# Sequence-numbered buffers, softmax denominators in the residual add, a second order of steps 4 to 9, first statistics first, two output projections inside the last attention

**Profile.** The page is one execution under the profiler, slowest core; times in us unless marked ns, Lnnn a source line. Parts: engine busy times, 40 slices in busy tenths (PEclk is TensorE's granted clock), DMA queues, the critical chain, the costliest instruction groups (busy, mean ns, idle before and its releaser), DMA issues.

```text
span 1518.5 us, 29770 instructions
## 1 busy us (share of the span) xinstructions
PE 1285.2 (85%) x10740; PEld 1111.1 (73%) x10740; DVE 1274.9 (84%) x2807; ACT 894.8 (59%) x1918; POOL 1294.0 (85%) x638
## 2 busy tenths in 40 slices
PE   2455969899897989899898989989798989989996
PEld 1334858878786878878787877878687887878884
DVE  3868998989898998989898998989899898989540
ACT  2666657575756657575765758565675757564201
POOL 2999989989998999989898999989899998987022
PEclk9556979999999999999999999999999999999997
DMA  4231313234160613415160433416051431512132
GB/s 162 98 141 56 144 40 131 81 123 131 44 210 32 178 45 147 108 64 190 43 210 3 164 90 125 129 43 211 29 166 60 152 102 70 171 43 57 44 79 76
DMA packets 75093, 159.03 MB, mean 105 GB/s; under 512 B 7425, under 2 KB 57794, under 8 KB 66498
## 3 DMA queue, kind: packets, MB, share of 16 engines
q1 hardware_dynamic: 74946, 157.12, 32.2%
HBM read 113.58 MB, written 9.44 MB: 81 GB/s over the span
## 4 chain that ended last, share of the span: by engine, by line
PE 33%; DVE 27%; issue 17%; POOL 14%; ACT 5%; DMA 3%; SPq 0%; DVEq 0%; POOLq 0%; ACTq 0%
PE mb L1111 14%; DVE h L864 11%; POOL yside L479 8%; PE mb L1130 6%; PE hT L1098 5%; POOL v L468 5%; DVE acc L908 4%; ACT ytmp L586 2%; PE mb L1120 2%; PE mb L1139 2%; DVE y L888 2%; DMA late<-rw_rows 2%; PE mb L1213 2%; POOL mixT L491 2%; DVE qkv L908 1%
## 5 line engine op out<-in xcount | busy, mean ns | idle before, releaser
L864 DVE TENSOR_TENSOR_SCAN h<-abar,v 128x512 f32<-128x512 f32 x512 | 619.6, 1211 | 10.2 <-POOL v L468 8.6
L572 ACT ACTIVATE abar<-dt,negA 128x512 f32<-128x512 f32 x480 | 333.2, 694 | 361.9 <-DVE h L864 361.7
L468 POOL TENSOR_TENSOR v<-u,bb 128x1024 f32<-128x1024 f32 x224 | 528.1, 2362 | 5.6 <-DMA u<-u_next 5.5
L1111 PE MATMUL mb<-whi,xhi 128*128 128x192 f16 x2048 | 506.9, 248 | 3.0 <-DVE outt L1024 1.4
L1111 PE MATMUL mb<-wlo,xhi 128*128 128x192 f16 x2048 | 506.6, 247 | 0.0
L1111 PE MATMUL mb<-whi,xlo 128*128 128x192 f16 x2048 | 506.5, 247 | 0.0
L479 POOL TENSOR_TENSOR yside<-yside,ytmp 128x768 f32<-128x768 f32 x224 | 413.4, 1845 | 86.3 <-ACT ytmp L586 85.6
L1098 PE MATMUL hT<-ident,h 128*128 128x128 f32 x2048 | 288.1, 287 | 137.2 <-ACT ytmp L586 72.4
L1098 PEld LDWEIGHTS hT<-ident,h 128*128 128x128 f32 x2048 | 240.9, 148 | 172.4 <-DVE h L864 139.0
L908 DVE SCALAR_TENSOR_TENSOR acc<-mb,rws,acc 128x192 f32<-128x192 f32 x896 | 312.5, 406 | 40.4 <-PE mb L1111 38.2
L1130 PE MATMUL mb<-wo,mixT 128*128 128x256 f32 x1024 | 256.7, 411 | 45.4 <-DVE outt L1024 39.7
(11 more groups left out here) (134 smaller groups left out, 1256.8 us busy)
## 6 DMA issues: line engine op xcount, KB each, us to landing
bb<-b_rows SPq DMA_DIRECT2D x64, 1024.0 KB, 8.5
late<-rw_rows SPq DMA_DIRECT2D x64, 512.0 KB, 7.5
xt<-x_dram SPq DMA_DIRECT2D x16, 512.0 KB, 5.8
dt<-dt_next SPq DMA_DIRECT2D x16, 512.0 KB, 6.9
u<-u_next SPq DMA_DIRECT2D x16, 512.0 KB, 7.5
late<-x2a SPq DMA_DIRECT2D x16, 512.0 KB, 2.9
late<-late SPq DMA_DIRECT2D x16, 512.0 KB, 3.8
out_dram<-outt SPq DMA_DIRECT2D x16, 512.0 KB, 3.0
```

Of the source, the lines that this page charges most:

```text
L468: g.tensor_tensor(v[:, n % 4], src[:], bb[:, n, :].unsqueeze(1).broadcast_to([P, CH, L]), ALU.mult).then_inc(v_done, 1)
L572: a.activation(abar[half][:], src[:, half, :], ACT.Exp, scale=negA[:, half, n:n + 1]).then_inc(abar_done, 1)
L864: w.tensor_tensor_scan(h[:, n % 2, half, :], abar[half][:], v[:, n % 4, half, :], 0.0, ALU.mult, ALU.add).then_inc(scan_done, 1)
L1111: ins = m.matmul(dst, s[:, xs, c, t * P:(t + 1) * P], wt[:, c, e * QKV:(e + 1) * QKV], start=j == 0, stop=j == len(parts) - 1)
```

**Old kernel.**

| | before |
|---|---|
| median of 3 runs | 1514.48 us (1514.29 to 1519.71) |
| profiled execution's own time | 1520.26 us |
| span of the profiled execution | 1518.5 us |
| busy: TensorE, VectorE, ScalarE, GpSimd | 1285.2, 1274.9, 894.8, 1294.0 us |
| chain that ended last, by engine | TensorE 33%, VectorE 27%, issue 17%, GpSimd 14%, ScalarE 5%, DMA 3% |
| one sequence in the steady part (the same subtraction `xlo` at 905.36 and 990.10 us) | 84.7 us |
| mean granted TensorE clock | 0.936 of full speed |

**Reference program.**

```python
x = x + scan(layernorm(x))
#   xp = x @ W_x.T ; dt = softplus(xp[:64] @ W_dt.T + b_dt) ; B, C = xp[64:80], xp[80:96]
#   h = exp(dt * A) * h + dt * B * x          (16 states a channel, along the 512 positions)
#   y = sum over states of h * C ; result y + x * D_param
x = x + ffn(layernorm(x))
#   rw = softmax over the chosen experts of cosine logits        (16 experts, 512 positions)
#   q, k, v = sum over e of rw[:, e] * (x @ W_q[e]), and so on   (head of 64)
#   attn = causal softmax(q k.T / 8) @ v
#   result = sum over e of (attn * rw[:, e]) @ o_proj[e]
```

**Change tried.**

- `dt`, `u`, C and the scan's result get two or three buffers chosen by the sequence's number; their DMA copies and the waits for them go.
- The routing weights are no longer divided by the softmax's sums on GpSimd; the residual add multiplies by the inverse sums. The routing weights are transposed and stored one iteration earlier, in the projecting stage.
- The residual add of output tile 2 goes from step 5 to step 4, behind the gating; the normalized input of the next sequence from step 5 to step 4, and the second copy of v from step 5 to step 9 on ScalarE.
- The first load is that of x, the first statistics come ahead of the constants, and the largest weight is found by a transpose, a reduction and a product with ones instead of a reduction over partitions on GpSimd.
- In the last two iterations the banks have orders of their own; in the last but one, projections 2 and 3 stand in steps 5 and 13 of the last sequence's attention. The last output is stored in four tiles.

```diff
 OUT_AT = {0: [0, 1], 4: [2], 5: [3]}
-RESIDUAL_AT = {0: [0], 1: [1], 5: [2], 6: [3]}
+DRAIN_OUT_AT = {5: [2], 13: [3]}
+DRAIN_RESIDUAL_AT = {0: [0], 1: [1], 7: [2], 14: [3]}
+RESIDUAL_AT = {0: [0], 1: [1], 4: [2], 6: [3]}
...
-    ("project", "e5.0:2 e5.1:1"), ("attend", "rw:3 pt1:0 pt0:2"),
+    ("project", "e5.0:2 e5.1:1 rw:3"), ("attend", "pt1:0 pt0:2"),
...
+DRAIN_USES = [
+    ("output", "op0:0 op1:2"), ("attend", "e13.0:3 e13.1:0 e14.0:2 e14.1:1 e15.0:3 e15.1:0 q:2 k:1"),
+    ("output", "op2:3"), ("attend", "s0:0 s1:2 s2:1 s3:0 pt1:1 pt0:0 pt23:2 pv:1"), ("output", "op3:3"),
+]
+LAST_USES = [("output", "op0:2 op1:1 op2:3 op3:0")]
...
-        dt = sb("dt", [P, CH, L])
-        u = sb("u", [P, CH, L])
+        dt = sb("dt", [P, 2, CH, L])
+        u = sb("u", [P, 2, CH, L])
...
+            load_x(0)
             e.dma_start(simf[:], sim.rearrange("(h p) n -> p h n", p=P)).then_inc(const_loaded, 16)
...
-            load_x(0)
...
-                    e.dma_start(dt[:], dt_next[:]).then_inc(dt_moved, 16)
...
-                    e.dma_start(u[:], u_next[:]).then_inc(u_moved, 16)
...
-                    e.dma_start(ccur[:], c_next[:]).then_inc(c_moved, 16)
...
-                    e.dma_start(x2c[:], x2b[:]).then_inc(x2c_moved, 16)
...
-                    e.dma_start(x2b[:], x2a[:]).then_inc(x2b_moved, 16)
...
+                if i == LAST:
+                    for t in range(T):
+                        wait_read(e, i, f"op{t}")
+                        e.dma_start(out[i - 3, t * P:(t + 1) * P], outt[:, t, :]).then_inc(out_stored, 16)
...
-                        g.partition_all_reduce(wmax[:, 3:4], wmax[:, 2:3], P,
-                                               bass.bass_isa.ReduceOp.max).then_inc(pool_wmax, 1)
...
-                        g.tensor_tensor(rwn[:], rwb[:], over_experts(rinv[:]), ALU.mult).then_inc(rwn_done, 1)
...
-                        a.activation(rwb[:], rw[:], ACT.Copy).then_inc(rw_kept, 1)
...
-                    if "prepare" in on and n == 5:
+                    if "prepare" in on and n == 4:
...
+            def residual(i, n):
+                for t in (DRAIN_RESIDUAL_AT if i == LAST - 1 else RESIDUAL_AT).get(n, []) if "output" in stages_of(i) else []:
+                    if t == 0:
+                        wait(dve, out_stored, (i - 3) * 16)
+                        dve.wait_ge(vec_att, step(VEC_ATT, "rinv", i - 3))
+                    wait_filled(dve, i, f"op{t}")
+                    b = i - 3
+                    w.scalar_tensor_tensor(out=outt[:, t, :], in0=shared(i, f"op{t}")[:, 0:D],
+                                           scalar=rinv[:, b % 2, t:t + 1], in1=x2[:, b % 3, t, :],
+                                           op0=ALU.mult, op1=ALU.add).then_inc(freed(i, f"op{t}"), 1)
...
+                    if i == -1 and n == 2:
+                        set_up_constants()
...
-                        w.tensor_tensor(outt[:, t, :], shared(f"op{t}")[:, 0:D], x2c[:, t, :],
-                                        ALU.add).then_inc(freed(f"op{t}"), 1)
+                    if n != 4:
+                        residual(i, n)
...
                     if "project" in on and n == 4:
                         gating(i)
+                    if n == 4:
+                        residual(i, n)
...
+                    if "project" in on and n == 11:
+                        pe.wait_ge(vec_gate, step(VEC_GATE, "rw", i - 1))
+                        turn(i, "rw", [rw[:, t, :] for t in range(T)])
...
-                            pe.wait_ge(rwn_done, i - 1)
-                            turn(i, "rw", [rwn[:, t, :] for t in range(T)])
...
+                    for t in DRAIN_OUT_AT.get(n, []) if i == LAST - 1 else []:
+                        out_projection(i, t)
...
+                        if i == -1 and n == 11:
+                            pe.wait_ge(vec_split, step(VEC_SPLIT, "max", 0))
+                            m.transpose(hT[1][0:1, P:2 * P], wmax[:, 2:3], ident[:]).then_inc(pe_wmax, 1)
+                        if i == -1 and n == 12:
+                            pe.wait_ge(vec_split, step(VEC_SPLIT, "top", 0))
+                            m.matmul(hT[1][:, 2 * P:2 * P + 1], ones[0:1, :], wmax[0:1, 3:4], start=True,
+                                     stop=True).then_inc(pe_wmax, 1)
```

More of the change, by code:

```diff
@@ L77, with uses_of @@
 ]
[L78 to L81, removed]
+DRAIN_USES = [
[3 more added lines that the diff above has]
+LAST_USES = [("output", "op0:2 op1:1 op2:3 op3:0")]
+LAST = NB + 2
+def uses_of(i):
+    steps = DRAIN_USES if i == LAST - 1 else LAST_USES if i == LAST else STEP_USES
+    on = stages_of(i)
+    return [(use.split(":")[0], stage, int(use.split(":")[1])) for stage, uses in steps for use in uses.split()
+            if stage in on]
 def stages_of(i):
@@ L92, in bank_use @@
 def bank_use(i, what):
[L94 to L105, removed]
+    k = BANK_OF[i][what]
+    names = [name for name, _, at in USES[i] if at == k]
+    before = sum(1 for j in range(-1, i) for _, _, at in USES[j] if at == k)
+    return before + names.index(what) + 1
+USES = {i: uses_of(i) for i in range(-1, NB + 3)}
+BANK_OF = {i: {what: at for what, _, at in uses} for i, uses in USES.items()}
+STAGE_OF = {use.split(":")[0]: stage for stage, uses in STEP_USES for use in uses.split()}
 VEC_SETUP = ["simsq", "floor", "root", "inv", "quot", "sum", "norm", "invnorm", "sim", "negA", "sg1", "sgate", "simlo"]
 ACT_SETUP = ["ln", "root", "expA", "expg", "simhi"]
-VEC_SPLIT = ["max0", "max1", "max", "unscale", "scale", "lo0", "lo1", "lo2", "lo3"]
+VEC_SPLIT = ["max0", "max1", "max", "top", "unscale", "scale", "lo0", "lo1", "lo2", "lo3"]
 ACT_SPLIT = ["hi0", "hi1", "hi2", "hi3"]
@@ L320, in columns, with part @@
             return 0 if "prepare" in on else T, 3 * T if "project" in on else T
-        def part(c):
-            return shared("logit")[:, c * T * NE:(c + 1) * T * NE].rearrange("p (t e) -> p t e", t=T)
+        def part(i, c):
+            return shared(i, "logit")[:, c * T * NE:(c + 1) * T * NE].rearrange("p (t e) -> p t e", t=T)
         def weight_part(j):
@@ L367, in spread, with store_out @@
                             b_rows[g * BG:(g + 1) * BG, :].partition_broadcast(P)).then_inc(b_spread[g], 16)
+            def store_out(i):
+                wait_read(e, i, "op3")
+                e.dma_start(out[i - 3].rearrange("(t p) c -> p t c", p=P), outt[:]).then_inc(out_stored, 16)
             def one(i):
                 on = stages_of(i)
-                if "scan" in on:
-                    dt_ready(e, i)
-                    wait(e, abar_done, i * 2 * NS)
-                    e.dma_start(dt[:], dt_next[:]).then_inc(dt_moved, 16)
-                    wait(e, pool_prep, step(POOL_PREP, "u", i))
-                    wait(e, v_done, i * NS)
-                    e.dma_start(u[:], u_next[:]).then_inc(u_moved, 16)
                 if isinstance(i, int) and i == 0:
@@ L384, in one @@
                     spread(-1, 3)
[L385 to L389, removed]
-                    e.dma_start(ccur[:], c_next[:]).then_inc(c_moved, 16)
[L391 to L397, removed]
-                    e.dma_start(x2c[:], x2b[:]).then_inc(x2c_moved, 16)
+                if "output" in on and i < LAST - 1:
+                    store_out(i)
                 if isinstance(i, int) and i == 1:
                     e.dma_start(wo[:], Wo.rearrange("(k p) c -> p k c", p=P)).then_inc(wo_loaded, 16)
[L401 to L407, removed]
-                    e.dma_start(x2b[:], x2a[:]).then_inc(x2b_moved, 16)
                 if "prepare" in on:
@@ L422, in one @@
                         spread(i, g)
-                if "attend" in on:
+                if "project" in on:
                     wait_read(e, i, "rw")
@@ L432, in one @@
                         for odd in range(2):
-                            rows = rw_rows.rearrange("(j h) t -> h j t", h=2)[odd][:, k * 2 * P:(k + 1) * 2 * P]
+                            rows = rw_rows[(i - 2) % 2].rearrange("(j h) t -> h j t", h=2)[odd][:, k * 2 * P:(k + 1) * 2 * P]
                             e.dma_start(spread_rw[odd * HD:(odd + 1) * HD, k],
@@ L499, in one @@
                     if "scan" in on:
-                        if n == 0:
-                            wait(pool, u_moved, (i + 1) * 16)
                         if n + 2 < NS:
-                            b_times_u(i, n + 2, u)
+                            b_times_u(i, n + 2)
                         if n - 2 in OFF:
@@ L525, in one @@
                             dt_ready(pool, i + 1)
-                            if "scan" in on:
-                                wait(pool, u_moved, (i + 1) * 16)
-                            g.tensor_tensor(u_next[:], dt_next[:], xnT[:], ALU.mult).then_inc(pool_prep, 1)
+                            g.tensor_tensor(u[:, (i + 1) % 2], dt[:, (i + 1) % 2], xnT[:], ALU.mult).then_inc(pool_prep, 1)
                         if n == 14:
@@ L532, in one @@
                         if n >= 14:
```

(114 more changed lines are left out.)

224 lines of the change are left out of this document (99 added, 125 removed).

**Outcome.** Faster: a run takes 4.1% less time than it did.

The changed kernel takes 1452.68 us (median of 4 runs, 1451.5 to 1455.16) against 1514.38 us before: ratio 0.959, 95% interval 0.956 to 0.963. The prediction was 1473 us between 1450 and 1498.

What follows compares the result with a forecast made beforehand. No engine alone was taken to set the pace: GpSimd, TensorE and VectorE wait for each other in order. 1514.5 less 24 (steady part), 10 (start) and 7 (end) gave 1473 us, between 1450 and 1498.

Steps and rivals of the forecast that it cites:

- The wait: TensorE's output projection 3, waiting for step 5's residual add (39.7 us a run), begins 2 to 3 us earlier in 14 sequences.
- The steady term: Steady part: GpSimd has 84.7 - 80.9 = 3.8 us a sequence to give back; 1.7 counted, 24 us in all.
- The start: Kernel start: moving the reduction over partitions off GpSimd to TensorE and VectorE lets product u run earlier, about 10 us.
- The end: Kernel end: two projections of 3.5 us leave the path ahead of the last attention, last store cut in tiles: 7 us.
- The copies: Buffer copies were DMA transfers that hardly anything waited for; moved denominators cost VectorE next to nothing.
- The way to a slower kernel: Projection 2 not ready after the gating, VectorE stalls up to 3.5 us in 14 sequences: 1546 us; slower 0.04.

**Why the prediction was right in direction and too small.**

The kernel became 61.7 us faster (1514.4 to 1452.7 us); 41 were forecast. The main cause is the pair of orders in steps 4 to 9: the residual add of output tile 2 directly behind the gating on VectorE, and two ScalarE operations taken out of step 5 (the normalized input, 2.08 us, and the second copy of v, 0.63 us). These two alone in the old kernel gave 1469.1 us, 45 of the 62 us, and cut the time of a sequence from 86.6 to 82.8 us in the profiled executions. They act in two ways: TensorE's clock no longer falls behind a 3 us wait, and both paths from the gating into step 6 get shorter.

- **The wait, right.** The forecast was that the output projection of tile 3 could begin 2 to 3 us earlier, because it no longer waits for the add. Its wait fell from 3.0 to 0.5 us in a typical sequence, and from 39.7 to 4.6 us over the run. With the add alone put back into step 5 the kernel took 1501.8 us.
- **The steady term, too small: 24 us forecast, 46.7 us measured between the 4th and the 16th sequence** of the two profiled executions, whose spans differ by 7.4 us more than the medians. The forecast was that GpSimd has 84.7 - 80.9 = 3.8 us a sequence to give back, of which 1.7 were counted. The step that failed is the 84.7 us: they were read from a single sequence, one in which TensorE's granted clock was 1.00 throughout. The mean is 86.6 us: in 8 of 11 sequences the clock fell to half behind the 3 us wait, for 3.4 or 6.8 us, and the sequence took 86.4 to 86.6 or 87.5 to 89.1 us. So GpSimd's slack was 5.7 us, and 3.9 of them were recovered instead of 1.7. From a sequence without a drop before to one in the changed kernel, 84.7 to 82.6 us, the gain is 2.1 us, near the 1.7; but no working led from 3.8 to 1.7, and the add alone, for which they were counted, left such a sequence at 84.2 to 84.7 us. That the size fits there is in part luck.
- **The clock, missed.** The forecast counted the wait alone and not what it did to TensorE's clock. With five products of constants worked off inside the wait and the order unchanged, the drops in steps 5 and 6 were gone, a sequence took 85.07 us, and the old kernel ran in 1501.7 us. That is 1.6 of the 3.9 us by the profiled executions, and 12 of the 45 us by the medians. Moving the add alone gave no more than that: 85.03 us a sequence and 1501.4 us. The other 2.3 us come from shortening the way from the gating into step 6. TensorE: Matmul & The Clock Gate, a page of the Trainium skill, puts the cost of such a stretch, in its section "HAM oscillation — how this bites in real kernels", at half its length. The trace of the old kernel agrees: 3.4 us at half clock made a sequence 1.7 us longer (84.74 to 86.4 us), and 6.8 us made it 2.8 to 4.3 us longer. In the changed kernel 3.4 us in steps 3 and 4 cost 0.6 us (82.6 to 83.2 us); what makes the difference was not tried.
- **ScalarE's path, missed.** The forecast spoke of TensorE's order alone and gave the ScalarE moves no price. In the old kernel the transposed state and ScalarE's decay were ready for step 6 within 0.13 us of each other wherever the clock had not fallen. The residual add alone gave 16 us (1501.4 us); the whole change without ScalarE's order took 1484.2 us; the whole change without the add took 86.4 us a sequence, near the 86.6 of before. Either order without the other is worth 0.3 to 1.6 us a sequence, both together 3.8: without a drop of the clock the two paths are side by side, each as long as the other. ScalarE's order was not tried alone in the old kernel; the 0.3 us are those of the whole change without the add. Which of its two moved operations counts was not tried either.
- **The start, too large: 10 us forecast, 6.5 to 8.2 measured** (6.5 at VectorE's first subtraction `xlo`, 8.2 at GpSimd's 4th product `y_next`). GpSimd's product u starts at 28.64 instead of 35.85 us. The reduction over partitions was in the way: before, u started 4.5 us after dt was complete, now within 0.1 us. But once it is gone the product waits for dt, whose last step starts at 27.28 us (30.08 before).
- **The end, a little too small, and only half for the reasons given: 7 us forecast, 9.5 measured** from the first output projection of the last iteration but one (62.4 to 52.9 us). The forecast was that two projections of 3.5 us leave the path ahead of the last attention and that the last store gets shorter. Ahead of that attention's scores 3.1 us went: one projection left the path, the other still stands in it (3.46 us at 1411.35). Another 2.9 us went in the attention up to the load of the routing weights, where their division on GpSimd and their transposes are no longer on the path, to which the forecast gave no price. From the last four projections on 4.1 us went; 2.3 of them came as the last 64 passes ran in 14.07 instead of 16.36 us, at a granted clock of 1.00 instead of 0.89. One of the moved projections now runs at 1426.74 in TensorE's wait ahead of them; whether that kept the clock up was not tried. Start and end together are nearly all of the 16 us by which the changed kernel beats the one with only the two orders; apart from each other they are read from the traces and were not tried.
- **The copies, right in the steady part.** Buffers without DMA copies and the denominators in the residual add were forecast to give next to nothing; a sequence takes 82.73 us with them and 82.84 us without.
- **The way to a slower kernel** (VectorE stalling for projection 2 ahead of the next scan) did not come: the add started 0.14 us after the start of the gating's last operation.

**What to carry to other kernels.**

Take the period of a pipeline from many repetitions, and look at what differs between a short and a long one, before sizing a wait: the shortest one hid 1.9 us of 86.6. When a wait is to be removed, look for the other engine that reaches the same point in the same microsecond; here two moves were worth 45 us together and at most 16 without each other. A wait of TensorE can cost time through the clock of the work behind it as well as through its length, and an experiment that fills the wait with work separates the two.

**What was not expected of the hardware.**

A wait of 3.0 us, in a stretch where TensorE was busy for 1.29 of 4 us, was followed by half clock in 8 of 11 sequences, and with 2.3 us of products in the same place it did not fall there in any sequence of that stretch: the old kernel became 12 us faster by doing more. Why the same wait of 3.0 us was followed by 6.8 us of half clock in some sequences, by 3.4 in others and by none in three stays open; nothing was tried on it. One float32 product of 128 x 256 showed as two passes of 0.22 us each in the timeline.
